# Rows for attention turned by DMA transposes instead of by TensorE, in a four-layer kernel on 8 cores

### Which function is being tuned?

```python
for l in range(4):                       # weights differ by layer
    shift1, scale1, gate1, shift2, scale2, gate2 = split(silu(c) @ W_ada + b_ada, 6)
    h = norm(x) * (1 + scale1) + shift1
    q, k, v = split_heads(h @ W_qkv + b_qkv)      # 16 heads of 9; layers 1 and 3 normalise q and k
    p = softmax(q * 9**-0.5 @ k.T)                # 512 keys
    x = x + gate1 * ((p @ v) @ W_proj + b_proj)
    h = norm(x) * (1 + scale2) + shift2
    x = x + gate2 * (gelu(h @ W1 + b1) @ W2 + b2) # layer 2: the best 2 of 4 experts
```

### What does the change do?

The products that turn parts and maxima, and their copies out of PSUM, are replaced by DMA transposes issued by SyncE. Parts are turned by eight heads at a time (128 x 1024 elements of bf16, 256 KB), maxima by four heads (128 x 512, 128 KB). A maximum is written into columns 96 and 97 of the query parts, and the whole block of 128 columns is turned again. The query parts get a buffer for each tile, the key parts' columns for minus one are written once, and the second product of scores reads 128 rows instead of 98. Up to eight transposes are in flight. The scheduler gets SyncE as a fifth engine. The weights of later layers are issued by GpSimd, and four products of zeros clear a PSUM bank, so that the values can have 10 columns instead of 32.

```diff
-    "rows_q": (("PE", 0.25), ("ACT", 0.55)), "rows_k": (("PE", 0.29), ("DVE", 0.65)),
+    "rows_q": (("SP", 2.0),), "rows_k": (("SP", 2.0),),
-    "max_rows": (("PE", 0.1), ("ACT", 0.5)),
+    "max_rows": (("SP", 1.2),),
...
+LANDING = 1.8
+ENGINES = ("PE", "ACT", "DVE", "POOL", "SP")
...
-        v_unit = [sb(f"v_unit{n}", [P, NT, H, OC]) for n in range(2)]
+        v_unit = [sb(f"v_unit{n}", [P, NT, H, HD + 1]) for n in range(2)]
...
-        mx_parts = sb("mx_parts", [P, NT, 2, H, 2], BF16)
+        q_early = sb("q_early", [P, max(PARTED), H, P], BF16)
...
-        q_parts2 = [sb(f"q_parts{n}", [P, H, MROW], BF16) for n in range(2)]
-        k_parts2 = [sb(f"k_parts{n}", [P, H, MROW], BF16) for n in range(2)]
+        q_parts4 = [sb(f"q_parts{n}", [P, H, P], BF16) for n in range(NT)]
+        k_parts2 = [sb(f"k_parts{n}", [P, H, P], BF16) for n in range(2)]
...
+            load_rest(sp, 0)
+            sp.wait_ge(pads_written, 2)
+            for n, step in enumerate(order["SP"]):
+                kind, l, t = step[0:3]
+                _, q_parts, k_parts, _ = projected(l, t)
+                if n >= LANDS:
+                    sp.wait_ge(rows_landed[n % LANDS], 16 * (n // LANDS))
+                if kind == "rows_k":
+                    heads = slice(step[3] * SPAN, (step[3] + 1) * SPAN)
+                    sp.wait_ge(k_split, no("split_k", l, t) + 1)
+                    parts, rows = k_parts[:, heads], k_rows[l % 2][:, heads, tile_cols(t)]
+                if kind == "rows_q":
+                    heads = slice(step[3] * SPAN, (step[3] + 1) * SPAN)
+                    sp.wait_ge(q_split, no("split_q", l, t) + 1)
+                    parts, rows = q_parts[:, heads], q_rows[:, heads, tile_cols(t)]
+                if kind == "max_rows":
+                    part, g = step[3:]
+                    heads = slice(g * G, (g + 1) * G)
+                    sp.wait_ge(max_split, no("max_split", *step[1:]) + 1)
+                    if part == LATE and t < PARTED[l]:
+                        sp.wait_ge(key_psum, use(KEY_BANKS, "exp", l, t, g, EARLY - 1) + 1)
+                    parts, rows = q_parts[:, heads], queries_with_max(l, t, heads)
+                sp.dma_start_transpose(rows, parts.rearrange("p h c -> p (h c)")).then_inc(rows_landed[n % LANDS], 16)
...
+            for g in range(NG):
+                pe.matmul(ps[:, OUTB, tile_cols(g)], nothing[:], nothing[:], start=True, stop=True)
...
-                if kind == "max_rows":
-                    t, part, g = step[2:]
-                    pe.wait_ge(max_split, no("max_split", *step[1:]) + 1)
-                    take(ACT_BANK, act_read, *step)
-                    for i in range(G):
-                        last = pe.matmul(ps[MROW:KROWS, ACTB, i * P:(i + 1) * P], mx_parts[:, t, part, g * G + i, :], identb[:],
-                                         start=True, stop=True)
-                    last.then_inc(max_rows, 1)
...
                     if kt == key_tiles(l, t, part)[0]:
-                        pe.wait_ge(act_read, use(ACT_BANK, "max_rows", l, t, part, g) + 1)
-                    if n == 0:
-                        pe.wait_ge(minus_in, 32)
+                        until_landed("max_rows", l, t, part, g)
...
-                    for i in range(G):
-                        last = pe.matmul(bank[0:MROW, i * P:(i + 1) * P], parts[:, g * G + i], identb[:],
-                                         start=True, stop=True)
-                    last.then_inc(key_psum if queries else max_psum, 1)
...
+            load_ada(pool, 1)
+            load_ada(pool, 2)
+            for m in range(1, LAYERS - 1):
+                signal(pool.memset(W[m]["tail"][:], 0.0), tails_cleared, m + 1)
+                load_qkv(pool, m)
+                load_rest(pool, m)
...
+                if step == ("head_rstd_q", 1, NT - 1):
+                    pool.wait_ge(mlp_psum, no("fc2", 0, NT - 1, 0) + 1)
+                    pool.wait_ge(mods_psum, max(no("mods", 0, i) for i in range(2)) + 1)
+                    pool.wait_ge(gates_psum, max(no("gate", 0, g) for g in range(2)) + 1)
+                    load_ada(pool, LAST)
+                    load_qkv(pool, LAST)
+                    load_rest(pool, LAST)
```

More of the change, by code:

```diff
@@ L45 @@
 KROWS = MROW + 2
+MAXC = slice(MROW, KROWS)
+SPANS = 2
+SPAN = H // SPANS
+LANDS = 8
 OC = 32
@@ L79, in key_tiles, with span @@
     return range(EARLY, NT) if part == LATE else range(EARLY)
+def span(g):
+    return g * G // SPAN
 def turning(l, t, part):
@@ L184, in chain_pre @@
         also((("xT", l, t, 0), "PE"), following("projected", (tail, "PE")))
-        put(qkv, xT, following("rows", (("rows_k", l, t, NG - 1), "PE"), 2),
-            following("queries", (("rows_q", l, t, NG - 1), "PE"), 2) if queries else None,
-            following("first_rows", (("rows_k", l, t, 0), "PE"), 2 if l == 0 else 1))
+        put(qkv, xT, following("rows", last(("rows_k", l, t, SPANS - 1)), 2),
+            following("queries", last(("rows_q", l, t, SPANS - 1)), 2) if queries else None)
         q = k = put(tail, (qkv, "PE"))
@@ L201, in chain_pre @@
             put(("split_q", l, t), q)
-        for g in range(NG):
-            put(("rows_k", l, t, g), last(("split_k", l, t)), following("row", last(("rows_k", l, t, g))))
+        for s in range(SPANS):
+            put(("rows_k", l, t, s), last(("split_k", l, t)), following("row", first(("rows_k", l, t, s))))
             if queries:
-                put(("rows_q", l, t, g), last(("split_q", l, t)), following("query", last(("rows_q", l, t, g))))
+                put(("rows_q", l, t, s), last(("split_q", l, t)), following("query", first(("rows_q", l, t, s))))
     def chain_post(l, t):
@@ L226, in chain_post @@
         return put(("add", l, t), last_fc2, last(("gate", l, 1)))
-    start = last(("rows_k", 0, NT - 1, NG - 1))
+    start = last(("rows_k", 0, NT - 1, SPANS - 1))
     for l in range(LAYERS):
-        ready = last(("rows_k", 1, NT - 1, NG - 1)) if l == LAST else start
+        ready = last(("rows_k", 1, NT - 1, SPANS - 1)) if l == LAST else start
         for i in range(2):
@@ L241, in dependencies @@
             for g in range(NG):
-                queries, keys = last(("rows_q", l, t, g)), last(("rows_k", l, kts[-1], g))
+                queries, keys = last(("rows_q", l, t, span(g))), last(("rows_k", l, kts[-1], span(g)))
                 split, rows = ("max_split", l, t, part, g), ("max_rows", l, t, part, g)
@@ L251, in dependencies @@
                 if part == LATE and t < PARTED[l]:
+                    also(last(split), last(("max_rows", l, t, SOON, NG - 1)))
                     also(last(rows), (("exp", l, t, g, EARLY - 1), "PE"))
@@ L265, in dependencies @@
             if t < PARTED[l]:
-                put(("share", l, t), *[last(("max_split", l, t, p, g)) for p in (SOON, LATE) for g in range(NG)],
+                put(("share", l, t), *[last(("max_split", l, t, LATE, g)) for g in range(NG)],
                     following("share", last(turn)))
@@ L293, in way @@
             else:
-                rank[p] = length[p] + max([rank[n] + (HOP if n[1] != p[1] else 0) for n in before[p]], default=0)
+                rank[p] = length[p] + max([rank[n] + hop(p[1], n[1]) for n in before[p]], default=0)
                 stack.pop()
@@ L505, in build @@
         share_less, share_ready = sem("share_less"), sem("share_ready")
-        max_psum, max_read, max_split, max_rows = (sem(n) for n in ("max_psum", "max_read", "max_split", "max_rows"))
+        max_psum, max_read, max_split = (sem(n) for n in ("max_psum", "max_read", "max_split"))
+        rows_landed = [sem(f"rows_landed{n}") for n in range(LANDS)]
+        pads_written = sem("pads_written")
         key_psum, key_read, pv_done = sem("key_psum"), sem("key_read"), sem("pv_done")
@@ L550, in projected, with landed, before_last, queries_with_max @@
             n = no("qkv", l, t) % 2
-            return qk2[n], q_parts2[n], k_parts2[n], rest2[n]
+            return qk2[n], q_parts4[t], k_parts2[n], rest2[n]
+        turn_of = {s: n for n, s in enumerate(order["SP"])}
+        def landed(*step):
+            n = turn_of[step]
+            return rows_landed[n % LANDS], 16 * (n // LANDS + 1)
+        def before_last(kind, l, t):
+            done = [s for s in order["PE"] if s[0] == "qkv"]
+            i = done.index(("qkv", l, t)) - 2
+            while i >= 0 and kind == "rows_q" and not with_queries(*done[i][1:]):
+                i -= 1
+            return landed(kind, *done[i][1:], SPANS - 1) if i >= 0 else None
+        def queries_with_max(l, t, h):
+            return q_early[:, t, h] if t < PARTED[l] else q_rows[:, h, tile_cols(t)]
         def copies(l, t):
@@ L558, in hidden_buffer, with load_ada, load_qkv, load_rest @@
             return no("fc1_last", l, t, e) % 2
+        def load_ada(queue, l):
+            queue.dma_start(ada[l], a["ada"][l]).then_inc(ada_in[l], 16)
```

(73 more changed lines are left out.)

54 lines of the change are left out of this document (12 added, 42 removed).

### Where does the old version spend its time?

The page is one execution under the profiler, slowest core; times in us unless marked ns, Lnnn a source line. Parts: engine busy times, 40 slices in busy tenths (PEclk is TensorE's granted clock), DMA queues, the critical chain, the costliest instruction groups (busy, mean ns, idle before and its releaser), DMA issues.

```text
span 514.4 us, 12244 instructions; the slowest of 8 cores (509.6 to 514.4 us)
## 1 busy us (share of the span) xinstructions
PE 442.9 (86%) x4698; PEld 313.1 (61%) x4698; DVE 355.2 (69%) x934; ACT 301.6 (59%) x641; POOL 99.2 (19%) x106
## 2 busy tenths in 40 slices
PE   2668899999997789999987779989999997869844
PEld 2345566777776456666766646567686785754424
DVE  5478768668654886678876588886868767685621
ACT  1446657676654476567766468665765775525611
POOL 2554000005355250000032220000000513102000
PEclk9888979999877998799999799999999999998956
DMA  8001900000000400000000000000000000000000
GB/s 198 30 1 34 294 3 3 2 2 2 3 1 1 121 2 1 1 2 3 2 1 2 1 1 2 3 1 3 2 1 2 1 1 2 2 0 1 3 0 6
DMA packets 2639, 9.48 MB, mean 18 GB/s; under 512 B 652, under 2 KB 1292, under 8 KB 2435
## 3 DMA queue, kind: packets, MB, share of 16 engines
q1 hardware_dynamic: 2584, 8.71, 6.1%
HBM read 8.64 MB, written 0.07 MB: 17 GB/s over the span
## 4 chain that ended last, share of the span: by engine, by line
PE 71%; DVE 15%; ACT 6%; issue 4%; DMA 1%; SPq 1%; POOL 1%; ACTq 0%; DVEq 0%; POOLq 0%
PE ps L703 11%; PE ps L628 10%; PE ps L689 10%; PE ps L669 8%; PE ps L629 8%; PE ps L758 7%; PE ps L783 4%; PE ps L676 3%; DVE mx L976 3%; PE ps L768 3%; PE ps L770 3%; PE ps L712 2%; PE ps L624 1%; DVE k_rows L1143 1%; DVE k_parts L1137 1%
## 5 line engine op out<-in xcount | busy, mean ns | idle before, releaser
L976 DVE TENSOR_REDUCE mx<-ps 128x1 f32<-128x512 f32 (+1 forms) x208 | 129.1, 643 | 35.0 <-PE ps L669 33.8
L812 ACT ACTIVATE probs<-ps 128x512 f32<-128x512 f32 x208 | 116.4, 593 | 31.0 <-PE ps L689 28.4
L669 PE MATMUL ps<-k_rows,q_rows 96*128 96x512 bf16 (+1 forms) x208 | 75.5, 385 | 13.1 <-DVE k_rows L1143 7.8
L703 PE MATMUL ps<-probs,v_unit 128*32 128x128 f32 x1664 | 80.3, 285 | 3.0 <-ACT probs L812 1.6
L689 PE MATMUL ps<-q_rows,k_rows 98*128 98x128 bf16 x832 | 77.6, 225 | 4.0 <-ACT q_rows L804 1.7
L689 PEld LDWEIGHTS ps<-q_rows,k_rows 98*128 98x128 bf16 x832 | 56.0, 100 | 28.5 <-issue 7.7
L1184 POOL TENSOR_TENSOR rstd<-var,half 128x1 f32<-128x1 f32 x29 | 16.2, 559 | 295.0 <-DVE var L1037 225.5
L1089 DVE SCALAR_TENSOR_TENSOR hid<-hid,hid_x 128x640 f32<-128x640 f32 x50 | 41.2, 826 | 28.8 <-ACT hid L852 22.1
L628 PE MATMUL ps<-hT,main 128*128 128x128 f32 (+1 forms) x250 | 56.0, 308 | 4.7 <-ACT hT_tail L832 4.3
L1143 DVE TENSOR_SCALAR k_rows<-ps 96x512 bf16<-96x512 f32 x64 | 43.4, 682 | 19.8 <-PE ps L783 19.2
L804 ACT ACTIVATE q_rows<-ps 2x512 bf16<-2x512 f32 x68 | 40.1, 589 | 28.2 <-PE ps L676 27.3
(11 more groups left out here) (167 smaller groups left out, 624.8 us busy)
## 6 DMA issues: line engine op xcount, KB each, us to landing
main<-in_main SPq DMA_DIRECT2D x1, 2666.0 KB, 16.9
main<-in_main SPq DMA_DIRECT2D x3, 720.0 KB, 8.3
ada<-in_ada SPq DMA_DIRECT2D x4, 432.0 KB
main<-in_main SPq DMA_DIRECT2D x4, 216.0 KB
X<-in_x SPq DMA_DIRECT2D x1, 288.0 KB, 4.8
ada_tail<-in_ada_tail SPq DMA_DIRECT2D x4, 54.0 KB
tail<-in_tail SPq DMA_DIRECT2D x3, 72.0 KB
tail<-in_tail SPq DMA_DIRECT2D x1, 180.2 KB
```

The source lines that it names most:

```text
L669: pe.matmul(bank[:, 0:width], q_rows[0:MROW, h, tile_cols(t)], keys[0:MROW, h, 0:width], start=True, stop=True).then_inc(max_psum, 1)
L703: last = pe.matmul(ps[OC * i:OC * (i + 1), OUTB, g * P:(g + 1) * P], v_unit[l % 2][:, kt, g * G + i, :], probs[:, n % RING, i, :], start=( ...
L812: act.activation(flat(probs[:, n % RING]), ps[:, KEYB + bank % 2], ACT.Exp).then_inc(key_read, 1)
L976: dve.tensor_reduce(mx[:, t, part, step[3]:step[3] + 1], scores[:, 0:width], AX.X, ALU.max).then_inc(max_read, 1)
```

### How long did it take before?

| what | before |
|---|---|
| median of three runs | 521.61 us |
| the profiled execution's span | 514.4 us |
| TensorE busy | 442.9 us (86%) |
| VectorE busy | 355.2 us (69%) |
| ScalarE busy | 301.6 us (59%) |
| GpSimd busy | 99.2 us (19%) |
| DMA over the span | 9.48 MB |
| mean granted TensorE clock, by core | 0.921 to 0.931 |

### What was predicted before the run?

TensorE was taken to bound the kernel. 41 us off the chain plus some 20 us the order can use, less 23 to 30 us, gave 31 to 38 us: 521.6 becomes about 486 us, range 452 to 550.

### Faster or slower?

The kernel now needs 6.3% more time.

| what | before | after |
|---|---|---|
| median, 4 runs each | 519.89 us | 550.82 us |
| ratio, 95% interval | | 1.0635, 1.0561 to 1.071 |
| the profiled execution's span | 514.4 us | 546.9 us |
| TensorE busy | 442.9 us (86%) | 415.4 us (76%) |
| VectorE busy | 355.2 us (69%) | 315.6 us (58%) |

One of the four runs before, of 539.56 us, was in a slower state of the chip that either kernel can meet, and the ratio leaves it out.

The account below looks back on a forecast made before the run.

Parts of the forecast that it names:

- one landing at 3 to 4 us: Each DMA transpose, from issue to landing: estimated 3 to 4 us, the nearest row being a 288 KB load at 4.8 us.
- five places: Start, three layer boundaries and last layer: little hides two moves in a row, 2 to 3 us each, 20 to 30 us.
- perhaps 3 us more: Weight loads that now run beside the first transposes: claimed to cost perhaps 3 us more.
- 43.4 and 69.9 us: Work leaving VectorE (43.4 us, L1143) and ScalarE (40.1 us, L804, and 29.8 us, L886), mostly run beside TensorE.
- 54 to 78 us of products: TensorE: 736 products turning query and key parts and maxima go, 54 to 78 us of its time.
- products off the chain (36 us): Chain share of the turning products on TensorE: L783 4% and L676 3%, which is 36 us.
- the 61 us that were to be saved: Savings in the sum: 41 us off the chain plus some 20 us more of TensorE and VectorE time.
- some 20 us more that the order can use: Freed TensorE and VectorE time that the instruction order can use: some 20 us more, beyond 41 us off the chain.
- The rival named: SyncE's one in-order queue: 126 moves of 4.8 us hold it over 500 us, kernel near 590 us; slower at all: 0.23.

### Why was the prediction wrong?

The prediction was 486 us, some 35 us gained; the change lost 31 us. With the instruction order of the kernel before, two causes of equal size make up the loss, the landings of the turned maxima and the weight loads, some 15 us each. A third fact explains why no gain was left to set against them.

**Cause one: the turned maxima have a longer way.** With the instruction order of the kernel before, the change takes 549.95 us (ratio 1.0596); with the maxima alone back on TensorE it takes 538.56 us (1.0308). The difference of the ratios is 0.029, or 15 us, with about 4 us of uncertainty by the two intervals. (Ratios are compared, since the kernel before took 516.95 us beside the one and 521.31 us beside the other.) A group of maxima needs four products and a ScalarE copy of 0.59 us before; as a transpose it lands 2.4 to 2.5 us after the issue, and the second product of scores cannot start before. The prediction had sized one landing at 3 to 4 us, rather too long for maxima, and then held that between tiles other work hides it, except at five places. That is the step that failed: landings made 82 us of the chain in the old order, and many of them stood in the middle of a tile's attention, where TensorE stood 41.4 us for rows with maxima.

**Cause two: weight loads.** With the transposes of the query and key parts alone, no weight bytes beside them and the start not delayed, the kernel takes 521.34 us (1.0015); with the change's weight loads it takes 538.56 us (1.0308): again 0.029, 15 us, with about 4 us of uncertainty. The prediction gave "perhaps 3 us more". It overlooked that GpSimd also makes the first rstd: the first normalised tile comes at 17.16 us instead of 7.48 us. And it took contention for small: a landing of 3.3 us took 17.33 us while layer 3's weights loaded. The weight part without any transposes costs only 1.0% (525.37 us), so most of the rest is, by this argument, the meeting of the two. Late start and meeting were not undone one by one. How bad that can be the kernel with the loads of layers 1 and 2 moved to 47 us shows: 582.02 us, with TensorE busy for 8.9 of 50 us.

The Trainium skill says on the page DMA: Bandwidth & Descriptors, in Queues, rings and completion order, that each DMA engine takes turns between the queues that have work, packet by packet. The trace agrees in kind: 99,060 of the changed kernel's 100,614 packets are under 512 bytes, so that a transpose has many turns to wait for, and with the loads moved to 47 us a packet of the transposes' queue took an estimated 159 ns of an engine between 50 and 100 us, against 25 ns over the changed kernel's span. That each turn was waited for behind a weight packet no run here shows. Nor was it tried whether loads issued by SyncE would do the same beside transposes.

**Why nothing was gained.** The sizes of what goes were right: VectorE lost 39.6 us and ScalarE 66.8 us of busy time, where the prediction had 43.4 and 69.9 us. TensorE lost only 27.5 us where 54 to 78 us of products were to go. The clock explains the difference. Of TensorE's busy time, 69 of 442.9 us before and 125 of 415.4 us after fell in stretches at 1.2 GHz, by the clock records of the two traces. With these counted half, the work is 408 us at the full level before and 353 us after: an estimate of 55 us gone, at the lower end of the forecast. (Busy time times the core's mean granted clock gives 408 and 348 us, but that mean counts idle time too.) The same sum for the kernel before in the change's order, with 172 of 493.7 us at 1.2 GHz, is again 408 us, which bears the arithmetic out. But of the 55 us, some 28 came back, because more of the products ran at 1.2 GHz; in that time TensorE was idle 131.5 us instead of 71.5 us. The prediction had no term for the clock at all; it read products off the chain (36 us) and subtracted them as if the time around them stood still. In the run with the parts' transposes alone, 99 of 426.2 us of busy time were at 1.2 GHz, or 376 us of work: 32 us of work gone, 15 of them given back by the clock and the other 17, and a little more, as idle time. Hence 1.0015 and no gain.

**The sum itself** had a slip. The places where nothing hides a move were 20 to 30 us and the weight loads 3 us more, which is 23 to 33 us and not 23 to 30. With that the 61 us that were to be saved leave 28 to 38 us. That moves the middle of the forecast by 2 us at most and changes nothing above.

**The order.** The prediction had "some 20 us more that the order can use". The scheduler did make another order, and for the same products it is 91 us worse (608.09 us against 516.95 us). With transposes it comes out level with the old order (550.82 and 549.95 us): it hides landings behind attention, DMA falling from 15% of the chain to 7% and TensorE's waits for rows with maxima from 41.4 to 9.7 us. But TensorE's idle time as a whole stays (133.7 and 131.5 us), as other waits take the place; before the last products of the hidden layers they grow from 12.2 to 17.2 us. So the long way of the maxima is paid as waits in the old order and as the order itself in the new one. The order was no gain, and undoing it gives nothing back either.

**The rival named** was one SyncE queue held for 4.8 us by each move, which would end near 590 us. It is not what happened in the change: a move held SyncE 1.2 us (median), 170 us in all 126, and the longest, 5.17 us, stood beside layer 3's weight loads. Only with the loads moved to 47 us did the queue itself stand long, 25.01 us for one move. Its direction was right for another reason.

**What stays open.** The shares were taken apart in the old order. In the change's own order, the kernel without weight bytes took 541.62 us, of which about 6 us belong to a disturbance of that experiment. That leaves 3% for the transposes, the same size; the split between maxima and parts was not measured there. The parts of the change were also put back in one sequence alone, first the maxima, with weight loads beside them, and then the loads, so that how far the two shares depend on each other is not known. How much of the low clock is cause and how much effect is open as well: 560 added products raised it only from about 0.84 to 0.86 (slowest cores: 0.838 to 0.846) and cost 19 us.

### What carries over to other kernels?

Moving work off a busy engine is worth what stands on the longest dependent chain, so price the new way's latency at each place where its result is next needed, and count as idle whatever no other work covers; on TensorE more idle time went here with a lower clock, which took back some 28 of 55 us. A round trip of 2.5 us in the middle of a loop of products is no substitute for one of about half that (an estimate from the copy of 0.59 us and four products), even when it frees two engines, while transposes of the same kind ahead of the loop cost nothing that could be measured here (1.0015, 0.9973 to 1.0058), and gained nothing. Keep bulk loads out of stretches in which small DMAs are waited for, and off an engine whose first result starts the kernel.

### What was not expected of the hardware?

- Transposes and weight loads in flight together did not share the bandwidth, they lost it: 48 to 120 GB/s at a DMA share of 0.93 to 1.53, against 310 GB/s for the changed kernel's loads at 12 to 24 us, alone. In those 50 us 0.89 MB of transposes and 2.96 MB of weights moved.
- A transpose of 128 KB lands in 2.4 to 2.5 us and one of 256 KB in 3.1 to 3.3 us; SyncE is held about 1.2 us by either.
- A VectorE copy of four columns took 6.02 us while GpSimd filled a tile. The Trainium skill has on the page GPSIMD Engine Reference, in Specifications, that GpSimd shares its SBUF interfaces with VectorE, and that they contend when VectorE's instruction is in a two-port mode or has two inputs in SBUF. This case agrees as to the sharing, with 6.02 us against 0.18 us; in which mode the copy ran, no run here shows.
- The granted clock follows the order of work strongly: the same products in another order ran at a mean clock of 0.83 instead of 0.92 on the slowest cores, and TensorE was busy 51 us longer for the same work. On six of the eight cores the clock was 0.85 to 0.87 and TensorE busy for 475 to 483 us, against 440 to 443 us on all cores before.
